# Query norms moved from a GpSimd pass into the masking operation of a two-layer local-attention kernel

### What does this kernel compute?

```python
# causal attention, each query also sees the next key
scores = einsum('bqd,bkd->bqk', rotate(x Wq), rotate(x Wk)) / sqrt(128)
mask = tril(ones((T, T)), k=1)
out = softmax(where(mask, scores, -inf)) @ V

# each of the two layers
q, k, v = split(shift_token(x) @ wqkv)          # 2048 x 512 each
q = q / clip(norm(q), 1e-12) * qs               # per head
k = k / clip(norm(k), 1e-12) * ksc
q, k = rotary_xpos(q, k)                        # q*cos*scale + rotate_half(q)*sin*scale
sim = einsum('bhwid,bhwjd->bhwij', 8*bq, bk)    # own window and the one before
sim = where(mask, -finfo.max, sim)
o = softmax(sim) @ bv
x = x + o @ wo                                  # then the feed-forward
```

### What does the change do?

The pass in which GpSimd clipped the inverse norm and multiplied q by it is gone. One VectorE operation per layer makes the negated, clipped inverse norms of all tiles (`qinv`), and each masking operation has a column of it as its scale in place of the constant -1.0; the mask's fill is -1e30 instead of -3e38. In the second layer the xPos factors are multiplied by the q and k scales in tiles 2 to 9 of the projection, not in between the tiles of the attention, and the slot of old keys is cleared. The first two cosine products are made by GpSimd in tiles 11 and 13 of the projection, and half a sine product comes one tile earlier. The load of ScalarE's exponential table comes behind the first save of keys and queries. In the first attention the DMAs of V's rows come ahead of those of the weights, and the part of the next key is added in PSUM, without the small multiplication ahead of it.

```diff
@@ DMA queue
+            def move_rows(j):
+                sp.wait_ge(s_v, j + 1)
+                rows = slice(max(4 * j, 1), 4 * j + 4)
+                sp.dma_start(vx[31:32, rows, :], v1[0:1, rows, :]).then_inc(s_vx[j], 16)
+            sp.wait_ge(s_const, 1)
+            move_rows(0)
+            move_rows(1)
             sp.dma_start(wqkv[:], w_qkv[0]).then_inc(s_wqkv, 16)
...
-            sp.wait_ge(s_const, 1)
-            for j in range(GROUPS):
-                sp.wait_ge(s_v, j + 1)
-                rows = slice(max(4 * j, 1), 4 * j + 4)
-                sp.dma_start(vx[31:32, rows, :], v1[0:1, rows, :]).then_inc(s_vx[j], 16)
-                if j == 1:
-                    load_table(0)
+            move_rows(2)
+            load_table(0)
+            move_rows(3)
             load_table(1)
@@ GpSimd
-                def normalise_q(t):
-                    T = TILES * l + t
-                    pool.wait_ge(s_nr, (TILES + 1) * l + min(t + 3, TILES + 1))
-                    q = qk_all[:, t, 0:HEADS, :]
-                    row = rn[:, t + 2, 0, :]
-                    g.tensor_scalar(row, row, 1.0 / NORM_MIN, None, ALU.min).then_inc(s_qc, 1)
-                    pool.wait_ge(s_qc, T + 1)
-                    g.tensor_tensor(q, q, row[:, :, None].to_broadcast([P, HEADS, DH]), ALU.mult).then_inc(s_qn, 1)
...
-                    if l and t == TILES - 5:
+                    if l and t == 1:
+                        pool.wait_ge(s_s, 2 * TILES * l)
+                        g.memset(kring[:, :, 3, :], 0.0).then_inc(s_kz, 1)
                         pool.wait_ge(s_tab, 64 * (l + 1))
-                        scale_cos(l, 0)
-                    if l and t == TILES - 4:
-                        scale_sin(l, 0)
-                    if t >= 2:
-                        normalise_q(t - 2)
-                    if t >= TILES - 2:
-                        front(t - (TILES - 2), TILES * l + t - (TILES - 2), t % 2)
-                normalise_q(TILES - 2)
-                normalise_q(TILES - 1)
+                    if l and 2 <= t < 10:
+                        (scale_sin if t % 2 else scale_cos)(l, t // 2 - 1)
+                    if t in (11, 13):
+                        front((t - 11) // 2, TILES * l + (t - 11) // 2, (t - 11) // 2)
...
-                    c = t // CHUNK + 1
-                    if l and c < TILES // CHUNK:
-                        if t % CHUNK == 0:
-                            scale_cos(l, c)
-                        if t % CHUNK == 1:
-                            scale_sin(l, c)
@@ ScalarE
                 root(rn[:, TILES:TILES + 2, 0], ss[:, TILES:TILES + 2, 0])
-                nc.scalar.preload_act_table(ACT.Exp)
...
+                    if t == -1:
+                        nc.scalar.preload_act_table(ACT.Exp)
@@ VectorE, first attention
                 dve.wait_ge(s_ri1, i + 1)
+                dve.wait_ge(s_pv1, ends1[i])
                 if i + 1 < TILES:
                     last = slice(96, 128)
-                    v.tensor_scalar(prow[last, i % 2:i % 2 + 1], pbuf[last, i % 2, P * (i + 1):P * (i + 1) + 1],
-                                    rinv[last, i % 2:i % 2 + 1], None, ALU.mult).then_inc(s_xp, 1)
-                    dve.wait_ge(s_xp, i + 1)
                     dve.wait_ge(s_vx[(i + 1) // 4], 16)
-                    v.scalar_tensor_tensor(x_tok[last, i, :], vx[:, i + 1, :], prow[last, i % 2:i % 2 + 1], x_tok[last, i, :],
-                                           ALU.mult, ALU.add).then_inc(s_xk, 1)
+                    v.scalar_tensor_tensor(ps[last, 6 + i % 2, 0:P], vx[:, i + 1, :], pbuf[last, i % 2, P * (i + 1):P * (i + 1) + 1],
+                                           ps[last, 6 + i % 2, 0:P], ALU.mult, ALU.add).then_inc(s_xk, 1)
                     dve.wait_ge(s_xk, i + 1)
-                dve.wait_ge(s_pv1, ends1[i])
@@ VectorE, end of the projection and masking
-                each_tile(0, TILES - 1, project)
+                each_tile(0, TILES - 2, project)
                 times_sin(0, TILES * l, 0, 0)
+                project(TILES - 2, 0)
                 times_sin(0, TILES * l, 0, 1)
                 project(TILES - 1, 1)
                 sum_q(TILES - 1, 1)
                 times_sin(1, TILES * l + 1, 1, 0)
                 invert(rn[:, TILES:TILES + 2, 0], TILES + 1)
                 times_sin(1, TILES * l + 1, 1, 1)
+                dve.wait_ge(s_nr, (TILES + 1) * (l + 1))
+                v.tensor_scalar(qinv[:], rn[:, 2:TILES + 2, 0, :], 1.0 / NORM_MIN, -1.0, ALU.min, ALU.mult).then_inc(s_qi, 1)
+                dve.wait_ge(s_qi, l + 1)
...
-                            v.tensor_tensor_reduce(..., scale=-1.0,
+                            v.tensor_tensor_reduce(..., scale=qinv[:, t, 2 * g + b:2 * g + b + 1],
                                                    scalar=-NEG, op0=ALU.add, op1=ALU.min, accum_out=smax[:, u, c:c + 1]).then_inc(s_mx, 1)
```

More of the change, by code:

```diff
@@ L30 @@
 NEG = -3.0e38
+NEG_LOCAL = -1.0e30
 NORM_MIN = 1.0e-12
@@ L94, in build @@
         rinv = sb("rinv", [P, 2])
-        prow = sb("prow", [P, 2])
         hs_hi, hs_lo = (sb(f"hs_{n}", [P, 2, P], R) for n in ("hi", "lo"))
@@ L99, in build @@
         v_dram = nc.dram_tensor("v_dram", (TILES, P, INNER), F, kind="Internal").ap()
+        qinv = sb("qinv", [P, TILES, HEADS])
         ss, rn = (sb(n, [P, TILES + 2, 2, HEADS]) for n in ("ss", "rn"))
@@ L146, in build @@
         s_t1, s_pv1, s_ri1, s_o1 = sem("p1_transposed"), sem("out1"), sem("rinv1"), sem("res1")
-        s_xp, s_xk = sem("next_key_prob"), sem("next_key_added")
+        s_xk = sem("next_key_added")
         s_te1 = {"scalar": sem("pt1_saved_by_scalar"), "vector": sem("pt1_saved_by_vector")}
@@ L153, in build @@
             "hs_high_staged", "hs_low_staged", "qkv_in_psum", "squared", "q_saved", "v_saved", "k_saved", "sumsq_made")]
-        s_nq, s_nr, s_qc, s_qn = sem("norm_rooted"), sem("norm_inverted"), sem("q_norm_clipped"), sem("q_normed")
+        s_nq, s_nr, s_qi, s_kz = sem("norm_rooted"), sem("norm_inverted"), sem("q_scale_made"), sem("old_keys_cleared")
         s_sqk, s_ssk = sem("k_squared"), sem("k_sumsq_made")
@@ L335, in _ @@
                         v = m[a:b, half, :]
-                        chain(g.affine_select(out=v, in_=v, compare_op=ALU.is_ge, fill=NEG, base=0,
+                        chain(g.affine_select(out=v, in_=v, compare_op=ALU.is_ge, fill=NEG_LOCAL, base=0,
                                               pattern=[[-1 if own else 1, WINDOW]],
                                               channel_multiplier=1 if own else -1))
-            chain(g.memset(mask2_first[0:64, 1, :], NEG))
+            chain(g.memset(mask2_first[0:64, 1, :], NEG_LOCAL))
             chain(g.memset(ss[:], 1.0))
@@ L415, in stage @@
                     g.tensor_tensor(hs_lo[:, u, :], src[:, P * t:P * (t + 1)], hs_hi[:, u, :].bitcast(F), ALU.subtract).then_inc(s_hl, 1)
-                def normalise_q(t):
-                    T = TILES * l + t
-                    pool.wait_ge(s_nr, (TILES + 1) * l + min(t + 3, TILES + 1))
-                    q = qk_all[:, t, 0:HEADS, :]
-                    row = rn[:, t + 2, 0, :]
-                    g.tensor_scalar(row, row, 1.0 / NORM_MIN, None, ALU.min).then_inc(s_qc, 1)
-                    pool.wait_ge(s_qc, T + 1)
-                    g.tensor_tensor(q, q, row[:, :, None].to_broadcast([P, HEADS, DH]), ALU.mult).then_inc(s_qn, 1)
                 def front(t, T, u):
                     pool.wait_ge(s_scaled, 3 * (TILES // CHUNK * l + t // CHUNK + 1))
-                    pool.wait_ge(s_qn, T + 1)
+                    pool.wait_ge(s_qs, T + 1)
                     pool.wait_ge(s_ks, T + 1)
@@ L686, in scores @@
                         pe.wait_ge(s_ks, TILES * (l + 1))
+                        after(pe, s_kz, l)
                     after(pe, s_mx, 8 * (T - 1))
@@ L854, in _ @@
                         act.wait_ge(s_t1, ends1[i - 2])
-                        act.wait_ge(s_xp, i - 1)
+                        act.wait_ge(s_xk, i - 1)
                     act_fn(pbuf[:, i % 2, 0:keys1(i)], ps[:, 0:4, :].rearrange("p b n -> p (b n)")[:, 0:keys1(i)], ACT.Exp,
@@ L1181, in times_sin @@
                     dve.wait_ge(s_scaled, 3 * (TILES // CHUNK * l + t // CHUNK + 1))
-                    dve.wait_ge(s_qn, T + 1)
+                    dve.wait_ge(s_qs, T + 1)
                     dve.wait_ge(s_ks, T + 1)
@@ L1205, in maximum @@
                             c, s = PAIRS * b + g, ps[:, score_bank(u, b), P * g:P * (g + 1)]
-                            v.tensor_tensor_reduce(sc[u][:, P * c:P * (c + 1)], s, (mask2_first if t == 0 else mask2)[:].rearrange("p a k -> p (a k)"), scale=-1.0,
+                            v.tensor_tensor_reduce(sc[u][:, P * c:P * (c + 1)], s, (mask2_first if t == 0 else mask2)[:].rearrange("p a k -> p (a k)"), scale=qinv[:, t, 2 * g + b:2 * g + b + 1],
```

### What does the profiler show before the change?

The page is one execution under the profiler, slowest core; times in us unless marked ns, Lnnn a source line. Parts: engine busy times, 40 slices in busy tenths (PEclk is TensorE's granted clock), DMA queues, the critical chain, the costliest instruction groups (busy, mean ns, idle before and its releaser), DMA issues.

```text
span 532.0 us, 12319 instructions
## 1 busy us (share of the span) xinstructions
PE 448.8 (84%) x4284; PEld 363.4 (68%) x4284; DVE 352.6 (66%) x1118; ACT 356.3 (67%) x1007; POOL 320.1 (60%) x312
## 2 busy tenths in 40 slices
PE   6668889988997699989984989986798989984972
PEld 3446778876775588878862767765687878863751
DVE  2488555557999977777633466996676767635464
ACT  2333443352996788878878476985788788877564
POOL 6724340001697977757661575999878787552691
PEclk9979999998998999999998898997999999998997
DMA  8640400000232422223381001332122222210002
GB/s 273 177 81 0 81 0 1 2 1 0 111 128 79 129 83 81 82 81 85 105 178 34 0 2 59 120 118 90 43 80 82 81 82 81 83 41 0 0 2 79
DMA packets 42185, 37.71 MB, mean 71 GB/s; under 512 B 21986, under 2 KB 28428, under 8 KB 42124
## 3 DMA queue, kind: packets, MB, share of 16 engines
q1 hardware_dynamic: 42124, 36.92, 23.8%
HBM read 27.47 MB, written 9.44 MB: 69 GB/s over the span
## 4 chain that ended last, share of the span: by engine, by line
PE 46%; DVE 16%; POOL 15%; issue 7%; ACT 6%; POOLq 0%; DVEq 0%; ACTq 0%
PE ps L725 5%; PE ps L716 5%; PE ps L704 4%; PE ps L671 4%; PE ps L693 4%; PE ps L564 4%; PE ps L672 3%; POOL qk_all L426 3%; PE ps L781 3%; DVE nmax L1047 3%; PE ps L782 3%; PE ps L783 3%; PE ps L584 2%; POOL big L433 2%; POOL gu_lo L484 2%
## 5 line engine op out<-in xcount | busy, mean ns | idle before, releaser
L915 ACT ACTIVATE big<-big,smax 128x128 f32<-128x128 f32 x256 | 99.2, 390 | 19.2 <-DVE smax L1206 19.2
L459 POOL TENSOR_TENSOR big<-big,sinv 128x1024 f32<-128x1024 f32 x32 | 60.7, 1897 | 52.2 <-DVE sinv L1212 52.2
L433 POOL TENSOR_TENSOR big<-qk_all,scaled 128x1024 f32<-128x1024 f32 x32 | 88.4, 2761 | 0.2
L671 PE MATMUL ps<-ident,big 128*128 128x128 f32 x256 | 65.5, 294 | 10.6 <-DVE big L1187 5.1
L1206 DVE CUSTOM_DVE_ANT_0 big<-ps,mask 128x128 f32<-128x128 f32 x240 | 53.1, 286 | 4.6 <-PE ps L693 3.8
L671 PEld LDWEIGHTS ps<-ident,big 128*128 128x128 f32 x256 | 37.3, 146 | 18.9 <-issue 10.2
L915 ACT ACTIVATION_READ_ACCUMULATOR big<-big,smax 128x1 f32 x256 | 48.2, 188 | 0.0
L704 PE MATMUL ps<-ident,big 128*128 128x128 f32 x256 | 39.4, 276 | 4.3 <-POOL big L459 2.4
L921 ACT ACTIVATE big<-ps 128x512 f32<-128x512 f32 x64 | 37.7, 589 | 7.2 <-PE ps L704 7.0
L413 POOL CAST hs_hi<-x 128x128 fp32r<-128x128 f32 x16 | 4.6, 290 | 61.8 <-DVE x L1093 54.7
L856 ACT ACTIVATE big<-ps,bias 128x129 f32<-128x129 f32 (+15 forms) x16 | 18.7, 1168 | 34.4 <-DVE bias L1050 34.4
(11 more groups left out here) (163 smaller groups left out, 1303.5 us busy)
## 6 DMA issues: line engine op xcount, KB each, us to landing
v_dram<-v_tmp SPq DMA_DIRECT2D x32, 256.0 KB, 2.0
vs<-v_dram SPq DMA_DIRECT2D x32, 256.0 KB, 2.8
vm<-v_dram SPq DMA_DIRECT2D x62, 128.0 KB, 3.1
scaled<-in_xpos SPq DMA_DIRECT2D x8, 512.0 KB, 6.2
qk_all<-in_rope SPq DMA_DIRECT2D x4, 512.0 KB, 8.0
wqkv<-in_w_qkv SPq DMA_DIRECT2D x2, 768.0 KB, 6.5
big<-in_x SPq DMA_DIRECT2D x4, 256.0 KB, 7.1
out<-qk_all SPq DMA_DIRECT2D x4, 256.0 KB, 2.3
```

Source lines behind the costliest of these rows:

```text
L433: g.tensor_tensor(tc[u].rearrange("p (s h) d -> p s h d", s=2), qk_all[:, t].rearrange("p (s h) d -> p s h d", s=2), scaled[:, 0, :, t:t + ...
L459: g.tensor_tensor(pr.rearrange("p (b k) -> p b k", b=8), sc[u].rearrange("p (b k) -> p b k", b=8), sinv[:, :, None].to_broadcast([P, 8, P] ...
L671: mm(ps[:, bank, P * g:P * (g + 1)], cos[:, c:c + P], ident[:], is_transpose=True, start=True, stop=False)
L915: act_fn(sc[u][:, P * c:P * (c + 1)], sc[u][:, P * c:P * (c + 1)], ACT.Exp, scale=-1.0, bias=smax[:, u, c:c + 1], accum_out=ssum[:, c:c + ...
```

### How long did it take before?

| what | us |
|---|---|
| median of 3 runs | 540.28 (537.34 to 542.55) |
| the profiled execution, its own time | 534.12 |
| its span in the trace | 532.0 |
| busy: PE / DVE / ACT / POOL | 448.8 / 352.6 / 356.3 / 320.1 |
| period of one tile in the projection (both layers) | 2.14 |
| usual period of one tile in the local attention: scores at 197.67 and 203.74 in the chain | 6.07 |
| layer 1, from its first multiplication by inverse sums (181.23) to its last output projection (276.20) | 94.97 |
| layer 2, the same (373.71 to 473.20) | 99.49 |
| chain of work that ended last, by engine | PE 46%, DVE 16%, POOL 15%, ACT 6%, issue 7% |

### What happened to the run time?

Slower: a run takes 7.6% more time than it did.

The changed kernel takes 578.7 us (median of 4 runs, 578.38 to 579.81) against 540.2 us; the ratio is 1.076 (95% interval 1.070 to 1.082). It is slower by 38.5 us. The prediction was 575 us, range 552 to 588. The span of the profiled execution went from 532.0 to 576.9 us. That is 44.9 us and not 38.5, since the profiled execution of the kernel before took 534.1 us, less than its timed runs (537.3 to 542.6).

What follows compares the result with a forecast made beforehand. The projection was taken to stay bound by VectorE's 2.14 us a tile. From 540.3 us, less 12.5 of gains, plus 49 for lost races, came about 577, given as 575 us, range 552 to 588.

Steps and rivals of the forecast that it cites:

- The step that the race is lost: Local attention: eight masking operations, 0.05 us longer each, put VectorE's half sine product behind GpSimd's cosine product in all twelve steps per layer.
- the lead of 0.06 us: Local attention, kernel before: VectorE's half sine product started 0.06 us ahead of GpSimd's cosine product, at 206.61 against 206.67.
- The step that a lost race costs 2.1 us: Local attention: each tile where VectorE's product comes second costs 2.1 us; 24 times is 51 us, less 2 already lost.
- The gains, said to be 12.5 us: Around the projection: 3 us from V's rows, 5 us from earlier first scores, 4.5 us from the second layer's scaling.
- The scaling taken out of the second layer's attention: Second layer's attention: without scaling between its tiles it runs like the first, 94.97 instead of 99.49 us, a 4.5 us gain.
- The wait of 5.27 us for V's rows: VectorE's wait for the moved rows of V shortens, taken as a gain of 3 us.
- The attentions, reckoned from the stretch ahead of each: Each layer's first scores come some 2.5 us forward through early cosine products and no query pass at the end: 5 us.

### Why was the prediction right?

**The main cause.** In the local attention VectorE makes half a sine product and GpSimd a cosine product out of the same tensors, and both are started by the same inverse of the sums. Before, VectorE came first by 0.05 us and its product took 0.69 us in most tiles; now it comes second in twelve tiles of each layer, typically by 0.37 us, its product then takes 2.53 us, and the tile 8.20 us instead of 6.07. The masking operation, whose scale became a column, is what pushed it back: 0.272 us from one to the next, not 0.211, eight times in a tile, 0.49 us in all. With the column alone put into the kernel before, that kernel went from 535.3 to 583.8 us; with the constant put back into the changed kernel, it went from 578.7 to 525.6 us.

**The step that the race is lost.** The prediction took the lead of 0.06 us and set against it eight times 0.05 us for the fetch of the column, read from other VectorE operations with and without one. The masking showed 0.061 each, 0.49 us a tile. With the column kept and GpSimd's product made to wait until VectorE's was done, the kernel took 530.6 us: of the 53 us that the column costs, 48 go when the order is set. What the column and that wait cost by themselves is the difference in a tile's period, 6.36 against 6.07 us; some 0.2 of the 0.49 us was hidden, as TensorE set the period before.

**The step that a lost race costs 2.1 us.** It was read from a single lost tile of the kernel before, 8.19 us against 6.07. In the changed kernel 24 tiles have at least 8.19 us; the prediction had left room for some to win, and none did. The price does not hang on how late VectorE is: its product ends 0.54 to 0.56 us after GpSimd's whether it starts 0.12 or 1.67 us behind it, and a tile lost by a spare operation of 0.12 us in the kernel before had 8.20 us as well. Some have more, 8.5 to 8.9, and the stretches of four successive tiles show why (us, busy time and instructions of each engine, then the granted clock of TensorE):

```profile
200.72:208.92 8.20, 6.19 (x97) 5.38 (x98) 6.69 (x22) 5.35 (x20) 4.21 (x2) 1.00 0.23 67
208.92:217.68 8.76, 6.75 (x80) 5.97 (x83) 6.70 (x22) 5.35 (x20) 4.21 (x3) 0.84 0.21 62
217.68:225.91 8.23, 7.21 (x121) 6.23 (x114) 5.67 (x22) 5.35 (x20) 4.24 (x2) 0.97 0.20 64
225.91:234.59 8.68, 6.67 (x80) 5.89 (x83) 6.70 (x22) 5.35 (x20) 4.21 (x2) 0.84 0.20 62
```

The output projections of the first two of these tiles, in brackets the wait ahead of them:

```profile
206.23 1.13 PE L712 MATMUL ps<-ot,wo 128*128 128x128 f32 x8 [2.01 <-DVE ot L1207]
...
214.43 1.69 PE L712 MATMUL ps<-ot,wo 128*128 128x128 f32 x8 [2.01 <-DVE ot L1207]
```

The clock is 2.4 GHz in the first tile and for a part of the second 1.2. TensorE had been idle for 2.01 us just before the slow matmuls, waiting for VectorE's copy, and just as long in the tile ahead, where the projection still took 1.13 us; what lets the clock fall in one of them and not in the other is not shown. Over the first layer's attention the granted clock is 0.92, and 1.00 in the kernel before and where GpSimd was made to wait. The prediction did not have this; the excess over 8.2 us in these 24 tiles comes to 3.3 us.

**The gains, said to be 12.5 us.** With the constant put back, the changed kernel took 525.6 us against 535.3, 9.7 us less (2.2%); the interval of 1.3 to 3.0% is 7 to 16 us, so the sum may be right. The stretches of single profiled executions come to less. The scaling taken out of the second layer's attention gave what was said: 96.02 to 91.77 us between the first and the last multiplication by inverse sums, 4.2 where 4.5 was forecast. The wait of 5.27 us for V's rows went, but the first attention ended only 1.8 us sooner and not 3; an addition on VectorE then fell into GpSimd's splitting of the weights (2.41 us, not 0.69), which is of the right size, but was not tried by itself. The attentions, reckoned from the stretch ahead of each, began 1.0 and 0.8 us sooner, not 2.5. The trace shows a half sine product, ahead of the last two tiles of the first layer's projection, that waits for GpSimd's early cosine product (2.11 us, not 0.69); how much of the shortfall that is was not tried. Together the stretches gave 7.8 us, and the end of the kernel became 1.2 us longer.

**How near the number came.** In part this is luck. Between the two profiled executions the span rose by 44.9 us: 51.6 in the periods of the two layers, by the comparison with the constant put back, less 6.7 of gains. The prediction had 49 less 12.5, which is 36.5. The median time rose by 38.5 us, close to that, because the kernel before was timed at 540.2 us and profiled at 534.1. The terms were right in kind; the price of the lost tiles was somewhat low, with the slower clock left out of it, and the gains, by these executions, were too high.

**Why the second one waits.** The Trainium skill, SBUF — State Buffer, section "Who interferes with whom", says that a VectorE instruction with two inputs in SBUF contends with a GpSimd instruction that reads SBUF, that the ports the two engines share are an exclusive lock, and that issue order decides who blocks. The traces agree: the half sine product has two SBUF inputs and takes 2.53 us when it is second by 0.37 us, 0.69 when it is first, and GpSimd's takes 2.36 when it is first and 2.85 when VectorE is 0.06 us ahead.

### What carries over to other kernels?

Before adding even a few hundredths of a microsecond to an operation that is repeated, look at what comes behind it on its engine and whether another engine starts at the same time on the same memory: here 0.49 us a tile cost 2.1. Where the timeline shows two such instructions 0.05 us apart, the order hangs on less than a small change adds, and a semaphore that sets it costs little: with one, the changed kernel ran at 530.6 us instead of 578.7. And an addition on an engine that another engine hides is paid only beyond that slack: of the 0.49 us, 0.29 were seen in the period once the order was set.

### What was not expected of the hardware?

- A column in place of a constant as scale costs the masking operation 0.061 us each time, for 128 elements; operations that follow one another do not hide it.
- The one operation that makes the inverse norms of all tiles, 128x128 from SBUF to SBUF with constants, took 2.38 us in the first layer, beside GpSimd's cosine product, and 0.21 us in the kernel in which that product was made to wait for VectorE's. The same page of the Trainium skill (SBUF — State Buffer, same section) says that such an operation can use both ports and can then contend with GpSimd. It cost little here: the first masking came at 173.59 us behind the long operation and at 173.27 behind the short one, where VectorE stood idle for 1.70 us until the scores were ready.
- A fixed delay need not lose every tile. With 0.12 us added in each tile of the kernel before, tiles of the first layer were mostly lost and won in turn (555.7 us, where the column made it 583.8): VectorE was through with the masking 2.02 us after the inverse of the sums behind a lost tile, and 2.08 us after it behind a won one.
